# Preparation reordered, and the row maxima of heads 2 to 14 turned by one matmul and carried by a 2 KB transfer

### Which function is being tuned?

```python
x = L0_attn_x                                   # (4, 1024, 128)
xn = _layernorm(x)
# attention: 16 heads of 8 channels
k, v, q = split(xn @ w_in, 3)
scores = einsum('bhqd,bhkd->bhqk', q, k) / sqrt(8)
scores = scores + _tisa_bias(amplitudes, sharpness, offsets, s)   # a function of key - query, per head
weights = softmax(scores)
out = einsum('bhqk,bhkd->bhqd', weights, v)
a, g = split(out @ w_gate + b_gate, 2)
attn = a * sigmoid(g)
# experts: 8, the best 2 of each token; 128 -> 2 x 256 -> 128
probs = softmax(xn @ router_w.T); topk_w, sel = top_k(probs, 2)
h = einsum('td,eid->tei', xn, w1)
y = h[..., 256:] * silu(h[..., :256])
ffn = einsum('tei,ehi,te->th', y, w2, combine)
return x + attn + ffn
```

### What was edited?

In the preparation, GpSimd zeroes `vu` before the tokens are normalised and the padding of `qs` (now as half as many fp32 elements) after it, waits there until all twelve blocks are normalised, and starts on `w1_rest(1)` only when the router's 18 steps are done. VectorE makes `amp_h` before the first copy of `xT`. The first bias store carries four heads' rows in place of one. The rows and the bias of head 1 are loaded, like those of head 0, from SBUF and right after them, ahead of the stores of the key and query parts; all three query stores now follow the key store. Sixteen transposes that nothing reads are added on TensorE before the loop.

For heads 2 to 14 `turn_max` is one matmul with the eight columns of `m2` as weights, which gives 8x128 where four gave 2x512; `copy_max` moves 8x128 into a new tile `mT`, and a 2 KB transfer on SyncE's queue (`load_max`) puts them in the two rows of `qs`. `key_scores` of these heads waits for that transfer. Heads 0, 1 and 15 go as before.

```diff
...
     BIAS_BUF = 5
+    DIRECT_BIAS = 4
     YU_BUF = 4
...
 
-            return 32 * (h // ROWS + 1) + (32 * (NPART - 1) if h % ROWS == 0 else 0)
+            return 32 * (h // ROWS + 1) + (32 * (NPART - 1) if h % ROWS < 2 else 0)
 
...
             return (2, 3) if u in EARLY_PAIR else (B_GATE, B_UP)
+
+        def by_copy(h):
+            return h < 2 or h == H - 1
+
+        def max_loads(h):
+            return 16 * sum(not by_copy(i) for i in range(h % ROWS, h + 1, ROWS))
 
...
         m2 = sb("m2", [P, MPART, QT], BF16)
+        mT = sb("mT", [MPART * QT, 2, P], BF16)
         attn = sb("attn", [P, QT, D])
...
         s_mc = sem("max_copied")
+        s_mr = [sem(f"max_rows_loaded{i}") for i in range(ROWS)]
         s_t = sem("key_scores_done")
...
 
-                def load_first_q(m):
-                    sp.dma_start(qs[m * RPART:(m + 1) * RPART, 0, :],
-                                 part(0, m)[0:HD].unsqueeze(1).to_broadcast([HD, NPART, Q])).then_inc(s_rl[0], 16)
+                def load_direct_q(h, m):
+                    sp.dma_start(qs[m * RPART:(m + 1) * RPART, h, :],
+                                 part(0, m)[h * HD:(h + 1) * HD].unsqueeze(1).to_broadcast([HD, NPART, Q])).then_inc(s_rl[h], 16)
+
+                def load_direct_k(h, m):
+                    sp.dma_start(ks[m * RPART:(m + 1) * RPART, h, :],
+                                 parts_k[h * HD:(h + 1) * HD, :, :]).then_inc(s_rl[h], 16)
 
...
                 sp.wait_ge(s_p1[0], 1)
-                load_first_q(0)
-                store_q(0)
+                load_direct_q(0, 0)
+                sp.wait_ge(s_p2, 1)
+                load_direct_q(0, 1)
                 sp.wait_ge(s_bc, 1)
-                store_bias(sp, slice(0, 1), s_bs0)
-                sp.wait_ge(s_p2, 1)
-                load_first_q(1)
+                store_bias(sp, slice(0, DIRECT_BIAS), s_bs0)
                 sp.wait_ge(s_p3, 1)
-                load_first_q(2)
+                load_direct_q(0, 2)
                 sp.wait_ge(s_bs0, 16 * RB)
...
                 for m in range(NPART):
-                    sp.dma_start(ks[m * RPART:(m + 1) * RPART, 0, :], parts_k[0:HD, :, :]).then_inc(s_rl[0], 16)
+                    load_direct_k(0, m)
+                for m in range(NPART):
+                    load_direct_k(1, m)
+                for m in range(NPART):
+                    load_direct_q(1, m)
+                load_bias(sp, 1)
                 sp.dma_start(k_parts.rearrange("h d n t -> (h d) n t"), parts_k[:, :, :]).then_inc(s_pst, 16)
-                store_q(1)
-                store_q(2)
-                store_bias(sp, slice(1, HCOL), s_bst)
+                for m in range(NPART):
+                    store_q(m)
+                store_bias(sp, slice(DIRECT_BIAS, HCOL), s_bst)
+
+                def load_max(h):
+                    sp.wait_ge(s_mc, h + 1)
+                    if h >= ROWS:
+                        sp.wait_ge(s_t, 2 * QT * (h - ROWS + 1))
+                    sp.dma_start(qs[MR, h % ROWS, :].rearrange("n (t q) -> n t q", q=P),
+                                 mT[:, h % 2, :]).then_inc(s_mr[h % ROWS], 16)
 
...
                     sp.wait_ge(s_wl, min(E, (h - 1) * BW // (2 * I) + 1))
+                    if h == DIRECT_BIAS:
+                        sp.wait_ge(s_bst, 16 * RB)
                     load_bias(sp, h)
...
                 sp.wait_ge(s_pst, 16 * (NPART + 1))
-                load_rows(sp, 1)
-                sp.wait_ge(s_bst, 16 * RB)
-                load_bias(sp, 1)
                 load_rows(sp, 2)
...
                     if (h := head_at(k, MAX_AT)) is not None:
+                        if not by_copy(h):
+                            load_max(h)
                         if h == 0:
...
                                         base=0, pattern=[[-1, P]], channel_multiplier=1).then_inc(s_id, 1)
-                pool.wait_ge(s_id, 2)
-                nc.gpsimd.memset(qs[PAD:MR.start, :, :], 0.0).then_inc(s_zq, 1)
-                pool.wait_ge(s_zq, 1)
+                nc.gpsimd.memset(vu[:, :, :, :], 0.0).then_inc(s_vz, 1)
+                pool.wait_ge(s_vz, 1)
+                nc.gpsimd.memset(vu[:, :, :, HD:HD + 1], 1.0).then_inc(s_vz, 1)
                 nc.gpsimd.iota(prio[:, :], pattern=[[-1, E]], base=E, channel_multiplier=0,
                                allow_small_or_imprecise_dtypes=True).then_inc(s_zp, 1)
+                pool.wait_ge(s_id, 2)
                 nc.gpsimd.tensor_copy(ident_b[:, :], ident[:, :]).then_inc(s_id, 1)
+                nc.gpsimd.memset(one_s[:, :], 1.0).then_inc(s_os, 1)
+                pool.wait_ge(s_os, 1)
+                pool.wait_ge(s_xn, 4 * G)
+                nc.gpsimd.memset(qs[PAD:MR.start, :, :].bitcast(F32), 0.0).then_inc(s_zq, 1)
+                pool.wait_ge(s_zq, 1)
                 pool.wait_ge(s_xc, 1)
...
                 w1_rest(pool, 0)
-                nc.gpsimd.memset(vu[:, :, :, :], 0.0).then_inc(s_vz, 1)
-                pool.wait_ge(s_vz, 1)
-                nc.gpsimd.memset(vu[:, :, :, HD:HD + 1], 1.0).then_inc(s_vz, 1)
-                nc.gpsimd.memset(one_s[:, :], 1.0).then_inc(s_os, 1)
+                pool.wait_ge(s_wl, 1)
                 nc.gpsimd.memset(ones_f[:, :], 1.0).then_inc(s_onef, 1)
+                pool.wait_ge(s_onef, 1)
+                pool.wait_ge(s_dv, 18)
                 for e in range(1, 4):
...
 
-                def warm_up(n):
+                def warm_up(n, bank):
                     for i in range(n):
-                        nc.tensor.transpose(ps[:, B_GATE, 0:P], ident[:, :], ident[:, :])
+                        nc.tensor.transpose(ps[:, bank, 0:P], ident[:, :], ident[:, :])
 
...
                 pe.wait_ge(s_id, 2)
-                warm_up(WARM_UP)
+                warm_up(WARM_UP, B_GATE)
                 turn_tokens(0)
-                warm_up(6)
+                warm_up(6, B_GATE)
                 turn_tokens(1)
...
                 up(pe, 0)
+                pe.wait_ge(s_p3, 2)
+                warm_up(16, B_P[1])
 
...
                     if t == 0:
-                        pe.wait_ge(s_mc, h + 1)
+                        if by_copy(h):
+                            pe.wait_ge(s_mc, h + 1)
+                        else:
+                            pe.wait_ge(s_mr[h % ROWS], max_loads(h))
                         pe.wait_ge(s_one, ROWS)
...
                         pe.wait_ge(s_gs, gates(k))
-                    for t in range(QT):
-                        mm = nc.tensor.matmul(ps[MR, B_MAX, t * P:(t + 1) * P], m2[:, :, t], ident_b[:, :],
-                                              start=True, stop=True, tile_position=(0, MR.start))
+                    if by_copy(h):
+                        for t in range(QT):
+                            mm = nc.tensor.matmul(ps[MR, B_MAX, t * P:(t + 1) * P], m2[:, :, t], ident_b[:, :],
+                                                  start=True, stop=True, tile_position=(0, MR.start))
+                    else:
+                        mm = nc.tensor.matmul(ps[0:MPART * QT, B_MAX, 0:P], m2[:, :, :].rearrange("p n t -> p (n t)"),
+                                              ident_b[:, :], start=True, stop=True, tile_position=(0, 0))
                     mm.then_inc(s_mt, 1)
...
                 normalise_tokens(1)
-                xT_copy(0)
-                reciprocals(2)
-                normalise_tokens(2)
                 dve.wait_ge(s_mk, 16)
...
                                         ALU.mult).then_inc(s_bd, 1)
+                xT_copy(0)
+                reciprocals(2)
+                normalise_tokens(2)
                 xT_copy(1)
...
                     act.wait_ge(s_mt, h + 1)
-                    if h >= ROWS:
-                        act.wait_ge(s_t, 2 * QT * (h - ROWS + 1))
-                    nc.scalar.copy(qs[MR, h % ROWS, :], ps[MR, B_MAX, :]).then_inc(s_mc, 1)
+                    if by_copy(h):
+                        if h >= ROWS:
+                            act.wait_ge(s_t, 2 * QT * (h - ROWS + 1))
+                        nc.scalar.copy(qs[MR, h % ROWS, :], ps[MR, B_MAX, :]).then_inc(s_mc, 1)
+                    else:
+                        if not by_copy(h - 2):
+                            act.wait_ge(s_mr[(h - 2) % ROWS], max_loads(h - 2))
+                        nc.scalar.copy(mT[:, h % 2, :], ps[0:MPART * QT, B_MAX, 0:P]).then_inc(s_mc, 1)
 
...
```

### Where does the old version spend its time?

The page is one execution under the profiler, slowest core; times in us unless marked ns, Lnnn a source line. Parts: engine busy times, 40 slices in busy tenths (PEclk is TensorE's granted clock), DMA queues, the critical chain, the costliest instruction groups (busy, mean ns, idle before and its releaser), DMA issues.

```text
span 204.4 us, 4839 instructions; the slowest of 8 cores (197.1 to 204.4 us)
## 1 busy us (share of the span) xinstructions
PE 177.5 (87%) x1710; PEld 100.0 (49%) x1710; DVE 176.8 (86%) x458; ACT 144.2 (71%) x212; POOL 129.4 (63%) x141
## 2 busy tenths in 40 slices
PE   4824990798689899999999999999999999988993
PEld 4701370476467454455546545554544443433563
DVE  6999469986769999998998999899999999989823
ACT  4792264032122499997988899798989999999931
POOL 8085018149221997967797698869879979782000
PEclk9996698569889999999999999999999999999999
DMA  6993118314944016515043241505245230000001
GB/s 174 230 285 131 30 28 291 95 42 155 273 151 155 5 31 156 166 40 170 18 170 109 80 152 50 171 19 170 52 135 165 87 123 5 0 0 3 5 0 51
DMA packets 7719, 21.33 MB, mean 104 GB/s; under 512 B 1195, under 2 KB 3247, under 8 KB 7567
## 3 DMA queue, kind: packets, MB, share of 16 engines
q1 hardware_dynamic: 7151, 20.71, 33.0%
q10 hardware_dynamic: 544, 0.31, 0.8%
HBM read 19.17 MB, written 1.64 MB: 102 GB/s over the span
## 4 chain that ended last, share of the span: by engine, by line
PE 42%; POOL 12%; DVE 12%; issue 11%; DMA 9%; ACT 7%; SPq 5%; ACTq 0%; POOLq 0%; DVEq 0%
POOL z L561 11%; PE ps L682 9%; PE ps L667 8%; PE ps L645 6%; DMA bias_rel<-bias_h 5%; DVE xn L789 5%; PE ps L257 5%; ACT st L1011 3%; DMA bias<-bias_rel 3%; ACT pT L1018 3%; PE ps L202 2%; DVE biased_s L878 2%; PE ps L204 2%; PE ps L203 2%; PE ps L585 2%
## 5 line engine op out<-in xcount | busy, mean ns | idle before, releaser
L561 POOL TENSOR_TENSOR z<-st,bias 128x512 f32<-128x512 f32 x70 | 88.6, 1286 | 19.0 <-ACT st L1011 18.9
L878 DVE CUSTOM_DVE_ANT_0 biased_s<-ps,bias 128x512 f32<-128x512 f32 x128 | 82.9, 687 | 8.6 <-PE ps L645 5.1
L1018 ACT ACTIVATE pT<-z 128x1024 f32<-128x1024 f32 x64 | 67.4, 1063 | 0.6
L645 PE MATMUL ps<-ks,qs 72*128 72x512 bf16 x128 | 41.6, 394 | 10.3 <-DMA ks<-parts_k 5.2
L1011 ACT COPY st<-ps 128x512 f32<-128x512 f32 x70 | 39.7, 589 | 12.8 <-PE ps L667 11.8
L682 PE MATMUL ps<-pT,vu 128*32 128x128 f32 x1024 | 41.0, 279 | 1.1 <-ACT oT L998 1.1
L895 DVE TENSOR_TENSOR z<-ps,bias 128x512 f32<-128x512 f32 x58 | 38.7, 687 | 1.7 <-PE ps L667 1.7
L667 PE MATMUL ps<-qs,ks 98*128 98x512 bf16 x128 | 38.9, 384 | 1.1 <-DVE z L895 0.9
L682 PEld LDWEIGHTS ps<-pT,vu 128*32 128x32 f32 x1024 | 24.3, 109 | 23.3 <-issue 19.0
L230 ACT ACTIVATE th<-ps 128x512 f32<-128x512 f32 x16 | 9.5, 594 | 22.2 <-PE ps L204 22.2
L645 PEld LDWEIGHTS ps<-ks,qs 72*128 72x128 bf16 x128 | 11.3, 100 | 26.1 <-DVE negmax L878 12.8
(11 more groups left out here) (110 smaller groups left out, 191.9 us busy)
## 6 DMA issues: line engine op xcount, KB each, us to landing
bias<-bias_rel SPq DMA_DIRECT2D x16, 704.0 KB, 5.7
ks<-k_parts SPq DMA_DIRECT2D x15, 144.0 KB
bias<-w1T SPq DMA_DIRECT2D x4, 512.0 KB, 10.3
qs<-q_parts SPq DMA_DIRECT2D x15, 72.0 KB
w2s<-w2T SPq DMA_DIRECT2D x1, 1024.0 KB, 14.6
k_parts<-parts_k SPq DMA_DIRECT2D x1, 768.0 KB, 4.3
q_parts<-parts_q SPq DMA_DIRECT2D x3, 128.0 KB, 4.1
x_own<-x_q SPq DMA_DIRECT2D x1, 256.0 KB, 3.1
```

The source lines that it names most:

```text
L561: nc.gpsimd.tensor_tensor(z[:, k % Z_BUF, n, :], st[:, at % ST_BUF, :], bias[:, (k // QT) % BIAS_BUF, off:off + Q], ALU.add).then_inc(s_ga, 1)
L645: nc.tensor.matmul(ps[:, n, :], qs[0:KC, h % ROWS, t * P:(t + 1) * P], ks[0:KC, h % ROWS, n * 512:(n + 1) * 512], start=True, stop=True).t ...
L878: nc.vector.tensor_tensor_reduce(biased_s[:, n, :], ps[:, n, :], bias[:, h % BIAS_BUF, off:off + 512], -1.0, HIGHEST, ALU.add, ALU.min, ne ...
L1018: nc.scalar.activation(pT[:, k % PT_BUF, :, :], z[:, k % Z_BUF, :, :], ACT.Exp).then_inc(s_e, 1)
```

### What were the times without the change?

| what | us |
| --- | --- |
| time, median of 3 runs (lowest to highest) | 206.21 (204.87 to 206.35) |
| the profiled execution: time; span of its slowest core | 206.41; 204.4 |
| spans of the eight cores | 197.1 to 204.4 |
| busy: TensorE, VectorE, ScalarE, GpSimd | 177.5, 176.8, 144.2, 129.4 |
| of 20 us from 100 to 120 us: TensorE, VectorE, ScalarE, GpSimd | 20.00, 18.81, 17.97, 16.54 |
| of 20 us from 160 to 180 us: TensorE, VectorE, ScalarE, GpSimd | 19.28, 19.24, 19.32, 17.62 |
| VectorE's wait for a bias load, 45 to 64 us | 3.2 |
| TensorE's wait for the rows of head 1, at 49 us | 0.75 |
| normalising four blocks of tokens, second group (from 8.79 us) | 1.12 |
| transfer of one head's bias (704 KB), issue to landing, median | 5.7 |

### What happened to the run time?

Faster: a run takes 6.4% less time than it did.

| | before | after |
| --- | --- | --- |
| time, median of four executions | 206.28 us | 192.75 us |
| median of the three undisturbed ones (lowest to highest) | 206.21 us (204.87 to 206.35) | 192.26 us (192.22 to 193.24) |
| span of the slowest core in the profiled execution | 204.4 us | 190.4 us |
| spans of the eight cores there | 197.1 to 204.4 | 186.7 to 190.4 |

The ratio of after to before is 0.936, 95% interval 0.928 to 0.943: 13.5 us faster by the medians of four (14.0 by those of three), where 7.7 had been forecast. In some executions, of any kernel here, the cores of one die or both run at a mean granted clock near 0.83 and take about 20 us longer; where that happened in an experiment, only its other executions or its other cores are given.

What follows compares the result with a forecast made beforehand. From about 65 us TensorE paces the kernel, ScalarE, VectorE and GpSimd close behind; before that, a preparation chain. 206.2 - 3 (preparation) - 3.5 (second head) - 1.5 (maxima) = 198.2, forecast 198.5 us, range 194.5 to 203.5.

Steps and rivals of the forecast that it cites:

- the preparation: Before the loop: zeroing vu early and keeping GpSimd still saves 2.5 us, first bias addition some 3 us sooner; summed as 3.
- the maxima: Heads in the loop: four matmuls 0.38 to about 0.22 us, copy 0.58 to about 0.25, 13 heads; 1.5 us should show.
- the router's steps: Before the first bias addition: small steps lose GpSimd's company, so that addition (37.10 us) starts some 3 us sooner.
- the second head: Head 1's start: bias read directly ahead of big stores, removing VectorE's 3.2 us and TensorE's 0.75 us waits; 3.5 us counted.
- The way to a slower kernel: 2 KB transfer 1 us late for 13 heads behind 704 KB bias, contention in key path; near 210 us; slower: 0.05.

### Why the forecast had the direction right and the size wrong

**The main cause of the 13.5 us** is GpSimd's new order in the preparation, the largest of three parts. In the old kernel GpSimd cast, split and zeroed (the zeroing alone 3.51 us) while VectorE normalised the last tokens, and in some cores of an execution one VectorE instruction was shut out by it and took 4.88 us in place of 0.34. Such a core began the loop 5 to 8 us after the others, and since the time is that of the slowest core, that lateness was in the measured time. With only GpSimd's order put back the new kernel took 202.2 us in place of 192.75, with two of eight cores starting the loop at 37.1 and 39.0 us and ending at 197.7 and 200.2, the others ending at 190.4 to 192.7. Put alone into the old kernel, the new order saved 6.2 us (208.9 to 202.6 on one chip). The order of the transfers and the maxima brought the rest: undone alone in the new kernel they cost 6.5 and 3.6 us. The three costs add up to more than the 13.5 us, since each is taken at its worst core.

**The step that failed: the preparation was put at 3 us.** The forecast saw the normalising of 7.33 us where 1.12 was normal, then counted 2.5 of the 6.2 us, because GpSimd would move its other work closer to VectorE's copies. That work did move there, but the copies took 0.68 us beside it as they do without it; nothing was given back. Two amounts were missing. First, the idle TensorE and its clock were not in the sum: while VectorE was shut out on one of the late cores TensorE idled 6.3 us, its granted clock fell to 0.50 (1.2 GHz), and four projections took 3.44 us in place of 1.98; between two cores that began within 10 ns of each other, 4.7 us of lost normalising became 7.5 us of late loop. Second, the router's steps, in which VectorE computes each token's choice of experts, were in the sum with 0.5 us: without GpSimd's wait for them the loop started 2.0 us later on all cores. The stage from the third group to the first bias addition shrank by 9.6 us on the slowest core; on the ordinary cores, which took 19.2 us in most cases, by 2.5. The first addition came at 29.63 us in place of 37.10, 7.5 us sooner where 3 had been forecast.

**The mistake behind it.** The profile shows the slowest of eight cores. The forecast took its rows as what the kernel always does; they were what two cores of eight did. One look at the same stretch of another core would have shown 2.65 us beside 7.33, and so that the change would remove a late group and not just shorten a chain. How much that is worth depends on the other cores: the slowest ordinary one ended 1.9 us before the slowest of all.

**Right in mechanism and, between the heads, in size: the second head, forecast 3.5 us.** The distance from the first addition of head 0 to that of head 1 went from 15.42 to 12.08 us, 3.3 us. With the old order of transfers put back VectorE waited up to 5.7 us for that bias again, and the kernel took 199.1 to 199.8 us. That also started head 0 later by 1.2 us on average, an effect of the transfers that the forecast did not have.

**Right in mechanism, too small: the maxima, forecast 1.5 us.** The maxima of heads 2 to 14 are turned by one matmul, not four, and copied narrow, 8x128 in place of 2x512. The new matmul took 0.22 us for 0.38 and the copy 0.25 for 0.58. With the wide form put back the stage from head 1 to the end was 3.6 us longer: 2.0 us from the shorter work, and 1.6 us because TensorE's granted clock was down in the last stretch (0.57 against 1.00 from 185 to 189 us in one core of each), with gate matmuls, those behind the last head, of 2.90 us against 2.02. On the slowest core of the old kernel the same stage was 3.2 us longer than after; there the clock was down earlier, 0.92 and 0.74 from 50 to 55 and 55 to 60 us, and the gate matmuls took 2.02 us. The forecast had only the shorter work. Why TensorE keeps its clock at the end more often with the narrow form was not isolated.

**The way to a slower kernel did not come.** A 2 KB transfer queued behind 704 KB of bias was to come 1 us late for 13 heads. From 60 us to the end TensorE's matmuls waited 0.7 us for it in all on the slowest core, once, for a transfer of 1.65 us near the end of the loop.

**Range.** It reached down to 194.5 us; 192.75 lies below it. Of the missing 5.8 us the stages of the slowest cores show the preparation (4.5 us on the slowest core) and the stretch from head 1 on (1.7 us, 0.5 of them the maxima's shorter work, by the 2.0 us above, and the rest the clock), less 0.2 us in the second head; that is 6.0 us by the spans, which fell by 14.0 us.

### What carries over to other kernels?

When the metric is the slowest core, compare the stage that a change touches on several cores before sizing it: a row that differs between cores (7.34 against 2.65 us here) marks a race between engines. Removing the race gains, beside what it gives every core, only the late group's distance to the slowest of the other cores: in the old kernel the slowest late core ended at 204.4 us and the slowest other one at 202.5. The same reordering saved 6.2 us in the old kernel and cost 9.4 us when taken back in the new one, whose other cores lay closer together. Keep GpSimd idle, or at work that nothing waits for, while VectorE runs a short chain that TensorE depends on, and count with an idle TensorE the lower clock that can follow (0.50 here, after 6.3 us). Split a saving in work from a saving in clock by looking at the duration of the same matmuls.

### What did the runs show that was not expected?

- VectorE lost 1.5 or 6.2 us from starts that the trace hardly tells apart: in two cores whose third group started at 12.37 us and GpSimd's cast at 12.31 and 12.32, the four instructions took 2.65 and 7.34 us. What decides between the two was not isolated.
- Without the long zeroing but with GpSimd's casts beside it, the normalising took the same on all eight cores of the profiled execution (3.96 or 3.97 us), and did not vary from core to core.
- In the new kernel the stretch from head 1 to the end has two lengths, 148.5 to 148.7 us on seven cores and 150.1 on one, by the granted clock of the last matmuls (2.02 against 3.32 us for sixteen).
